# Two layers of a graph network on one core: P V made for two batches at once, and the small work of three layer norms divided anew

**Profile.** The page is one execution under the profiler, slowest core; times in us unless marked ns, Lnnn a source line. Parts: engine busy times, 40 slices in busy tenths (PEclk is TensorE's granted clock), DMA queues, the critical chain, the costliest instruction groups (busy, mean ns, idle before and its releaser), DMA issues.

```text
span 424.4 us, 14858 instructions
## 1 busy us (share of the span) xinstructions
PE 411.3 (97%) x4736; PEld 378.9 (89%) x4736; DVE 389.3 (92%) x2004; ACT 391.2 (92%) x1544; POOL 360.7 (85%) x461
## 2 busy tenths in 40 slices
PE   9999999999999999999999999999999999999784
PEld 8788999999999999999999999999999999898663
DVE  3898999999999999999999999999999999999985
ACT  4899999999999999999999999999999999989874
POOL 5778798888899888889988888988888897886975
PEclk9999999999999999999999999999999999999999
DMA  8801121122222112222211222221222110010012
GB/s 239 246 26 52 52 77 53 38 76 76 64 76 76 47 46 75 77 64 77 74 38 56 76 76 64 76 70 39 60 78 70 44 52 15 21 33 25 2 39 100
DMA packets 24829, 28.09 MB, mean 66 GB/s; under 512 B 2224, under 2 KB 20656, under 8 KB 24752
## 3 DMA queue, kind: packets, MB, share of 16 engines
q1 hardware_dynamic: 24752, 27.14, 21.6%
HBM read 18.74 MB, written 8.39 MB: 64 GB/s over the span
## 4 chain that ended last, share of the span: by engine, by line
PE 78%; ACT 8%; DVE 6%; POOL 4%; issue 3%; POOLq 0%; DVEq 0%; ACTq 0%
PE v_bank L1092 18%; PE kq_bank L1092 18%; PE w_bank L1092 9%; PE s_bank L1133 7%; PE oy_bank L1151 7%; PE kq_bank L1141 6%; PE v_bank L1141 5%; PE oy_bank L1167 5%; ACT probs L375 5%; DVE s_bank L707 1%; ACT probs_t L397 1%; PE w_bank L1085 1%; DVE x L758 1%; POOL x_bias L233 1%; POOL probs L187 1%
## 5 line engine op out<-in xcount | busy, mean ns | idle before, releaser
L375 ACT ACTIVATE probs<-s_bank,neg_max 128x128 f32<-128x128 f32 x512 | 187.7, 399 | 3.0 <-DVE neg_max L707 2.9
L187 POOL TENSOR_TENSOR probs<-probs,row_inv 128x512 f32<-128x512 f32 x128 | 134.4, 1051 | 3.8 <-DVE row_inv L715 3.6
L707 DVE CUSTOM_DVE_ANT_0 s_bank<-s_bank,block_add 128x128 f32<-128x128 f32 x512 | 135.0, 312 | 1.8 <-PE s_bank L1133 1.7
L375 ACT ACTIVATION_READ_ACCUMULATOR probs<-s_bank,neg_max 128x1 f32 x512 | 122.5, 239 | 0.0
L209 POOL TENSOR_TENSOR tu_rstd<-tu_mv,minus_half 128x2 f32<-128x2 f32 x60 | 42.7, 711 | 36.0 <-DVE tu_mv L754 34.1
L707 DVE DVE_READ_ACCUMULATOR2_ANT neg_max<- 128x1 f32 x512 | 72.5, 142 | 0.0
L1092 PE MATMUL kq_bank<-xt_hi,wqkv_hi 128*128 128x256 f32 x248 | 55.8, 306 | 0.5 <-ACT probs_t L397 0.3
L1092 PE MATMUL kq_bank<-xt_hi,wqkv_lo 128*128 128x256 f32 x248 | 49.7, 282 | 0.0
L1092 PE MATMUL kq_bank<-xt_lo,wqkv_hi 128*128 128x256 f32 x248 | 49.6, 281 | 0.0
L241 POOL TENSOR_TENSOR xb<-x_in,beta_b 128x256 f32<-128x256 f32 x64 | 46.9, 735 | 2.5 <-DMA x_in<-in_x 2.5
L226 POOL TENSOR_TENSOR o_rstd<-o_mv,minus_half 128x1 f32<-128x1 f32 x64 | 39.3, 613 | 9.9 <-DVE o_mv L737 9.8
(11 more groups left out here) (98 smaller groups left out, 1166.2 us busy)
## 6 DMA issues: line engine op xcount, KB each, us to landing
xt_in<-in_x_cols SPq DMA_DIRECT2D x32, 256.0 KB, 3.6
x_in<-in_x SPq DMA_DIRECT2D x32, 256.0 KB, 2.9
result<-out_sb SPq DMA_DIRECT2D x64, 128.0 KB, 2.4
wqkv<-in_L_gnn_w_qkv SPq DMA_DIRECT2D x3, 256.0 KB, 3.3
wproj<-in_L_gnn_w_proj SPq DMA_DIRECT2D x1, 256.0 KB, 5.0
wgnn<-in_L_gnn_weight SPq DMA_DIRECT2D x1, 256.0 KB, 8.0
b_proj_b<-in_L_gnn_b_proj SPq DMA_DIRECT2D x1, 128.0 KB, 5.6
beta_b<-in_L_gnn_ln_beta SPq DMA_DIRECT2D x1, 128.0 KB, 5.6
```

The lines of the kernel that those rows point to most:

```text
L187: nc.gpsimd.tensor_tensor(p, p, row_inv[:, b % SR, 2 * i:2 * i + 2, :, None].to_broadcast([128, 2, KC, N]), ALU.mult).then_inc(normed[i], 1)
L375: last = nc.scalar.activation(probs[:, b % PR, j, c], s_bank[j][:, D * (b % 2) + N * c:D * (b % 2) + N * c + N], ACT.Exp, bias=neg_max[:, ...
L707: last = nc.vector.tensor_tensor_reduce(out=s, in0=s, in1=block_add[:], scale=-SCALE, scalar=HUGE, op0=ALU.add, op1=ALU.min, accum_out=neg ...
```

**Old kernel.**

| | before |
|---|---|
| median of 3 runs | 426.58 us |
| the profiled execution | 426.23 us |
| its span | 424.4 us |
| TensorE matmul (PE) busy | 411.3 us, 97% |
| TensorE weight load (PEld) busy | 378.9 us, 89% |
| VectorE (DVE) busy | 389.3 us, 92% |
| ScalarE (ACT) busy | 391.2 us, 92% |
| GpSimd (POOL) busy | 360.7 us, 85% |
| PE, DVE, ACT, POOL busy in the 100 us from 200 to 300 | 100.00, 94.55, 96.37, 89.28 us |
| granted TensorE clock in that stretch | 1.00 |

**Reference program.**

```python
# for each batch, 8 heads of 32
q, k, v = split_heads(x @ w_qkv)
attn = softmax(where(adj == 0, -inf, q @ k.T * 32 ** -0.5))
o = merge_heads(attn @ v) @ w_proj + b_proj
t = x + o + (o - mean(o)) * rsqrt(var(o) + 1e-5) * gamma + beta
x1 = (t - mean(t)) / sqrt(var(t) + 1e-5)
u = x1 + (adj @ x1) @ w_gnn + b_gnn
out = (u - mean(u)) / sqrt(var(u) + 1e-5)
```

**Modification.** Five things change. `attend` makes P V for two batches in one go, in both halves of `oy_bank`, and one eviction makes the high part (and one subtraction the low part) for both. The factor 1 + gamma * rstd moves from ScalarE to GpSimd. In batches 1 to 57 the power of o is made in the instruction that makes the powers of t and u, which now has three columns. The sum with the bias of the projection goes to `o_sb` in SBUF, where its statistics, the multiplication by the factor and the addition of x then read it; before, they worked in `w_bank`, and the next projection waited for `t_made`, now for `o_made`. For even batches the variance of u comes from a sum of squares that ScalarE accumulates (`Square` with a last column that stands for eps), in place of `bn_stats` and `bn_aggr` on VectorE. All orders of calls are written anew: keys and queries are made two batches further ahead, head and tail differ too. The core of the diff; the orders of ScalarE, VectorE and GpSimd and the head and tail are left out (in the loop VectorE has `u_statistics` and `u_aggregate` once for two batches, GpSimd has two `o_factor` and no `o_power`, ScalarE one `o_high_part`, one `u_squares` and no `o_factor`):

```diff
-    XR, PR, VR, BR, SR, OR = 4, 4, 8, 8, 8, 4
+    XR, PR, VR, BR, SR, MR, OR = 4, 4, 8, 8, 8, 16, 4
...
-        minus_half = sb("minus_half", [128, 2])
+        minus_half = sb("minus_half", [128, 3])
...
-        o_mult = sb("o_mult", [128, PR, D])
+        o_sb, o_mult = sb("o_sb", [128, PR, D]), sb("o_mult", [128, PR, D])
...
+        u_sb, u_squared = sb("u_sb", [128, SR, D + 1]), sb("u_squared", [128, 2, D + 1])
+        tu_mv, tu_rstd = sb("tu_mv", [128, MR, 3, 2]), sb("tu_rstd", [128, MR, 3, 1])
...
             def tu_power(b):
                 if b == 0:
                     pool.wait_ge(raw_set, 7)
                 pool.wait_ge(t_moments, b + 1)
                 if b >= LATE:
-                    pool.wait_ge(u_moments, b - LATE + 1)
-                nc.gpsimd.tensor_tensor(tu_rstd[:, b % 8, :, 0], tu_mv[:, b % 8, :, 1], minus_half[:],
+                    u_moments_made(b - LATE)
+                if b + 1 < ALONE:
+                    pool.wait_ge(o_moments, b + 2)
...
+                nc.gpsimd.tensor_tensor(tu_rstd[:, b % MR, :, 0], tu_mv[:, b % MR, :, 1], minus_half[:],
                                         ALU.pow).then_inc(tu_rstd_made, 1)
...
+            def o_factor(b):
+
+                if b == 0:
+                    pool.wait_ge(gamma_in, 16)
+                if 0 < b < ALONE:
+                    pool.wait_ge(tu_rstd_made, b)
+                    rstd = tu_rstd[:, (b - 1) % MR, 2]
+                else:
+                    pool.wait_ge(o_rstd_made, max(b - ALONE + 1, 0) + 1)
+                    rstd = o_rstd[:, b % SR]
+                nc.gpsimd.tensor_scalar(o_mult[:, b % PR], gamma_b[:], rstd, 1.0, ALU.mult, ALU.add).then_inc(o_mult_made, 1)

...
             def o_high_part(b):
-                act.wait_ge(pv_done, b + 1)
-                nc.scalar.activation(o_t_hi[:, b % PR], oy_bank[:, 0:D].rearrange("p (c n) -> p c n", c=KC),
-                                     ACT.Copy).then_inc(ot_hi_made, 1)
+                act.wait_ge(pv_done, b + 2)
+                nc.scalar.activation(o_t_hi[:, b % PR:b % PR + 2], oy_bank[:].rearrange("p (a c n) -> p a c n", a=2, c=KC),
+                                     ACT.Copy).then_inc(ot_hi_made, 2)
...
-            def o_factor(b):
-                if b == 0:
-                    act.wait_ge(gamma_in, 16)
-                act.wait_ge(o_rstd_made, b + 1)
-                nc.scalar.activation(o_mult[:, b % PR], gamma_b[:], ACT.Copy, bias=1.0, scale=o_rstd[:, b % SR]).then_inc(o_mult_made, 1)
...
+            def u_squares(b):
+                if b == 0:
+                    act.wait_ge(raw_set, 4)
+                    act.wait_ge(last_set, 1)
+                if b >= 4:
+                    act.wait_ge(squares_made, b // 2 - 1)
+                act.wait_ge(u_made, b + 1)
+                nc.scalar.activation(u_squared[:, b // 2 % 2], u_sb[:, b % SR], ACT.Square, scale=float(D) ** -0.5,
+                                     accum_out=tu_mv[:, (b + LATE) % MR, 1, 1:2]).then_inc(squares_made, 1)
...
             def o_low_part(b):
-                dve.wait_ge(ot_hi_made, b + 1)
-                low_part(o_t_lo[:, b % PR], oy_bank[:, 0:D].rearrange("p (c n) -> p c n", c=KC), o_t_hi[:, b % PR], ot_lo_made)
+
+                dve.wait_ge(ot_hi_made, b + 2)
+                nc.vector.tensor_tensor(o_t_lo[:, b % PR:b % PR + 2], oy_bank[:].rearrange("p (a c n) -> p a c n", a=2, c=KC),
+                                        o_t_hi[:, b % PR:b % PR + 2].bitcast(F32), ALU.subtract).then_inc(ot_lo_made, 2)
...
-                nc.vector.tensor_tensor(w_bank[:, 0:D], w_bank[:, 0:D], b_proj_c[:], ALU.add).then_inc(o_made, 1)
+                nc.vector.tensor_tensor(o_sb[:, b % PR], w_bank[:, 0:D], b_proj_c[:], ALU.add).then_inc(o_made, 1)

             def o_statistics(b):
                 dve.wait_ge(o_made, b + 1)
-                nc.vector.bn_stats(o_raw[:, b % SR, 0:6], w_bank[:, 0:D]).then_inc(o_stats, 1)
+                nc.vector.bn_stats(o_raw[:, b % SR, 0:6], o_sb[:, b % PR]).then_inc(o_stats, 1)

             def o_aggregate(b):
                 dve.wait_ge(o_stats, b + 1)
-                nc.vector.bn_aggr(o_mv[:, b % SR], o_raw[:, b % SR]).then_inc(o_moments, 1)
+                dest = tu_mv[:, (b - 1) % MR, 2] if 0 < b < ALONE else o_mv[:, b % SR]
+                nc.vector.bn_aggr(dest, o_raw[:, b % SR]).then_inc(o_moments, 1)

             def scale_o(b):
                 dve.wait_ge(o_mult_made, b + 1)
-                nc.vector.tensor_tensor(w_bank[:, 0:D], w_bank[:, 0:D], o_mult[:, b % PR], ALU.mult).then_inc(o_scaled, 1)
+                nc.vector.tensor_tensor(o_sb[:, b % PR], o_sb[:, b % PR], o_mult[:, b % PR], ALU.mult).then_inc(o_scaled, 1)

             def add_x(b):
                 dve.wait_ge(o_scaled, b + 1)
                 dve.wait_ge(x_added, b + 1)
-                nc.vector.tensor_tensor(t_sb[:, b % SR], w_bank[:, 0:D], xb[:, b % BR], ALU.add).then_inc(t_made, 1)
+                nc.vector.tensor_tensor(t_sb[:, b % SR], o_sb[:, b % PR], xb[:, b % BR], ALU.add).then_inc(t_made, 1)

...
             def u_aggregate(b):
-                dve.wait_ge(u_stats, b + 1)
-                nc.vector.bn_aggr(tu_mv[:, (b + LATE) % 8, 1], u_raw[:, b % SR]).then_inc(u_moments, 1)
+                dve.wait_ge(u_stats, b // 2 + 1)
+                nc.vector.bn_aggr(tu_mv[:, (b + LATE) % MR, 1], u_raw[:, b % SR]).then_inc(u_moments, 1)
...
             def attend(b):
-                pe.wait_ge(pt_made[0], b + 1)
-                pe.wait_ge(pt_made[1], b + 1)
-                pe.wait_ge(v_made, b + 1)
-                for c in range(KC):
+
+                pe.wait_ge(pt_made[0], b + 2)
+                pe.wait_ge(pt_made[1], b + 2)
+                pe.wait_ge(v_made, b + 2)
+                for a, c in itertools.product(range(2), range(KC)):
                     for j in range(HC):
                         first = 32 * (HC * c + j)
-                        last = nc.tensor.matmul(oy_bank[32 * j:32 * j + 32, c * N:c * N + N], v_sb[:, b % VR, first:first + 32],
-                                                probs_t[:, b % PR, j, c], start=True, stop=True)
-                last.then_inc(pv_done, 1)
+                        last = nc.tensor.matmul(oy_bank[32 * j:32 * j + 32, D * a + N * c:D * a + N * c + N],
+                                                v_sb[:, (b + a) % VR, first:first + 32],
+                                                probs_t[:, (b + a) % PR, j, c], start=True, stop=True)
+                last.then_inc(pv_done, 2)

...
             for t in range(8, B - 6, 2):
-                pe.wait_ge(pt_made[0], t - 3)
-                k_or_q(t, 0)
-                pe.wait_ge(ot_lo_made, t - 4)
+                pe.wait_ge(o_made, t - 5)
+                project(t - 5)
+                pe.wait_ge(pt_made[1], t - 3)
+                transform(t - 8)
+                pe.wait_ge(yt_lo_made, t - 7)
                 aggregate(t - 7)
-                k_or_q(t, 1).then_inc(kq_done, 1)
-                pe.wait_ge(v_made, t + 1)
-                transpose_probs(1, v_bank, t - 4)
-                pe.wait_ge(t_made, t - 5)
-                project(t - 5)
-                pe.wait_ge(kq_made, t + 1)
-                transpose_probs(0, kq_bank, t - 3)
-                pe.wait_ge(pt_made[1], t - 3)
-                transform(t - 7)
+                pe.wait_ge(kq_made, t + 2)
+                transpose_probs(0, kq_bank, t - 2)
+                pe.wait_ge(u_made, t - 7)
+                transpose_probs(1, v_bank, t - 3)
+                scores_of(t, 2)
                 pe.wait_ge(yt_lo_made, t - 6)
                 attend(t - 4)
-                pe.wait_ge(pt_made[0], t - 2)
-                k_or_q(t + 1, 0)
-                pe.wait_ge(u_made, t - 6)
-                values_of(t + 1)
-                k_or_q(t + 1, 1).then_inc(kq_done, 1)
+                pe.wait_ge(pt_made[0], t - 1)
+                k_or_q(t + 2, 0)
+                pe.wait_ge(pt_made[1], t - 2)
+                values_of(t + 2)
+                k_or_q(t + 2, 1).then_inc(kq_done, 1)
+                pe.wait_ge(o_made, t - 4)
+                project(t - 4)
+                pe.wait_ge(v_made, t + 3)
+                transform(t - 7)
+                pe.wait_ge(kq_made, t + 3)
+                transpose_probs(0, kq_bank, t - 1)
                 pe.wait_ge(ot_lo_made, t - 3)
                 aggregate(t - 6)
-                pe.wait_ge(v_made, t + 2)
-                transpose_probs(1, v_bank, t - 3)
-                pe.wait_ge(t_made, t - 4)
-                project(t - 4)
-                pe.wait_ge(kq_made, t + 2)
-                transpose_probs(0, kq_bank, t - 2)
-                pe.wait_ge(pt_made[1], t - 2)
-                transform(t - 6)
-                pe.wait_ge(yt_lo_made, t - 5)
-                attend(t - 3)
-                scores_of(t, 2)
-                pe.wait_ge(u_made, t - 5)
-                values_of(t + 2)
...
```

(247 more changed lines are left out.)

898 lines of the change are left out of this document (352 added, 546 removed).

**Effect.** New time over old: 1.0672, so slower.

The changed kernel takes 455.16 us (median of 4 runs, 454.11 to 456.77) against 426.54 us before (median of 4 runs): the ratio is 1.0672, with a 95% interval of 1.0638 to 1.0706. It is 28.6 us slower.

A forecast was written before the change was run, and what follows sets the result against it. TensorE was taken to bound the steady loop. Saving 0.3 us a pair gives 7.5 us over 25 turns; with 3 us back for waits, head and tail, 426.6 - 7.5 + 3 = 422 us, 80% range 415 to 432.

The forecast's parts named there:

- the waits: In the loop, four VectorE instructions a pair with both inputs in SBUF lose 0.2 to 0.4 us each against GpSimd.
- The other side that the prediction gave: Mutual waits cost both engines 0.45 us or more each; VectorE or GpSimd sets 12.7 us a pair, 434 us; slower 0.39.
- VectorE's room: In the loop, VectorE loses statistics of 0.41 us and an aggregate of about 0.2 us; waits eat most of that.
- What TensorE saves: One P V for two batches saves a 0.20 us gap and about 0.1 us of switch: 12.1 us a pair, not 12.4.
- The factor on GpSimd: GpSimd loses two powers of 0.62 us, gains two factors of 0.45 to 0.6 us, stays near 11 us a pair.
- ScalarE's square: In the loop, ScalarE gains one square of about 0.8 us with its accumulator; ScalarE comes to about 11.5 us a pair.
- Head and tail: The longer pipeline's head and tail, where the pair's two P V wait for the later batch, cost 1 to 2 us.

**Why the prediction was wrong.**

The prediction said 422 us, faster, with a range of 415 to 432 us; the kernel took 455.16 us against 426.54 us.

**The main cause.** The change puts o in SBUF, so that two VectorE instructions for each batch, o times the factor and plus x, have both inputs there. Such an instruction and GpSimd's instructions shut each other out: in the loop each of them began while a GpSimd instruction ran and ended 0.28 us behind the end of it. GpSimd is busy for nine tenths of the time. With nothing but these two instructions replaced by statistics of the same size with one SBUF input, behind the same waits (a kernel that leaves out the multiplication and the addition), the changed kernel took 422.86 us, 32.3 us less; and with nothing but o's place changed, the kernel before took 448.37 us, 21.7 us more. The Trainium skill (SBUF — State Buffer, section "SBUF: two separate sides") states an exclusive lock between a VectorE instruction with two SBUF inputs and a GpSimd instruction that reads SBUF. The traces agree: 1175 and 621 ns against 418 ns for the same shape with one input in PSUM.

**The step that failed is the size of this term, the waits.** The prediction named them, from one subtraction in the early loop that took 1.16 us, but put them at 0.2 to 0.4 us an instruction and counted them, with the longer head and tail, as 3 us in all. That subtraction, of 512 elements a partition, ended 0.55 us behind the GpSimd instruction in which it began; the loop's instructions, of 256, ended 0.28 us behind theirs. So what such an instruction costs follows from how long GpSimd's instruction still runs when it comes, and the ones that they met here took 0.9 to 1.45 us. Measured were 0.73 us more for the multiplication (1175 against 444 ns) and 0.20 us more for the addition, 0.47 us on average, or 1.9 us a pair. Its own figures did not give 3 us either: four waits of 0.3 us on a VectorE that it put at 11.15 us a pair (11.75 less 0.6) make 12.35 us, 0.25 us above its 12.1, and that is 6 us over 25 turns before any head and tail. GpSimd was to lose 0.3 us each time; it lost about 0.17 us (its multiplications 42 ns, its additions 169 and 86 ns on average, four and four a pair). The other side that the prediction gave, waits of 0.45 us or more with VectorE or GpSimd at 12.7 us a pair and 434 us in all, had the right cause and the right mean, and still too short a loop: 11.15 and four times 0.45 us are 12.95 us, and measured were 13.27 us.

**VectorE's room was overrated, too.** The prediction let VectorE lose 0.6 us a pair of u's statistics and hoped to fit the waits under 12.1 us. With one-input instructions VectorE was busy for 94.2% of 12.11 us, which is 11.4 us, only 0.3 us under the 11.75 us of the kernel before (94.55% of 12.43). One reason is the normalisation of t, which rose from 414 to 502 ns, twice a pair, in that run without two-input instructions. So 0.7 us were free under 12.11 us, and 1.9 us came: 11.4 + 1.9 is 13.3 us, which is the loop of the changed kernel. On an engine that is full, all beyond the room goes into the loop: 25 turns x (13.27 - 12.43) us is 21 us of the 28.6.

**What TensorE saves was right.** The prediction gave 0.3 us a pair for making P V once for two batches in place of twice, 12.1 us in place of 12.43. With one-input instructions, so that TensorE sets the loop, it took 12.11 us. The timeline of the weight loads of that kernel (start, length, and in brackets the idle time ahead) shows one gap of 0.20 us behind 32 loads of P V, where before one stood behind each 16:

```profile
203.45 0.81 PEld L1157 LDWEIGHTS oy_bank<-probs_t,v_sb 128*32 128x32 f32 x32
...
204.46 0.30 PEld L1097 LDWEIGHTS kq_bank<-xt_hi,wqkv_hi 128*128 128x128 f32 x2 [0.20 <-issue]
```

The two switches into P V, 0.13 us each before, fell away as well, and one gap of 0.16 us ahead of the scores came new; together that is the 0.3 us. This gain exists, but behind a full VectorE it is worth nothing.

**ScalarE and GpSimd.** The factor on GpSimd took 480 ns, within the 0.45 to 0.6 us that the prediction gave. The power of three columns took 857 ns where that of two had 712, which the prediction had not counted; with one-input instructions GpSimd was busy for 11.5 us a pair, not 11. ScalarE's square took 411 ns and its accumulator 192 ns, 0.6 us and not 0.8. None of these set the loop: ScalarE was busy for 89 us in 100, GpSimd for 91.

**Head and tail were underrated.** The prediction gave 1 to 2 us for both, as the P V of a pair waits for the later batch. In the profiled execution the head lost 5.4 us to the scores of batches 8 and 9, and for another reason. GpSimd's new order puts the high part of x of pair 4, whose transfer lands late, ahead of the first multiplication of the probabilities; it waited 8.15 us, and TensorE stood idle for 5.33 us. With the high parts of pairs 4 and 5 and the low part of pair 4 moved behind the first four multiplications the time fell to 449.38 us, 5.8 us less, and the scores of batches 8 and 9 began 2.2 us earlier than before the change; with only the first multiplication moved ahead it fell by 1.5 us, as the wait moved to the next ones. The order of these calls stands in the changed kernel, but the prediction did not follow it. How much the head loses also differs between executions: in the kernel with one-input instructions, which has the same calls there, the transfer had landed by 19.71 us and not 21.39, and the scores of batches 8 and 9 began 2.9 us late. By the two medians (5.8 us less, of which 2.2 us are a gain on the kernel before) the head's loss is about 3.6 us, an estimate. Behind batch 57 another 5.0 us were lost; with one-input instructions 73.7 us remain from there to the end against 76.9, so 3.2 us of the 5.0 go with the two-input instructions and 1.8 us with the new tail.

What stays open: a kernel with the whole arithmetic, the new orders and o in PSUM was not tried. The new orders let TensorE write the next projection while VectorE still works on o, so `w_bank` would have to be free for both. That the rest of the change is worth 3.7 us (422.86 against 426.54) is shown only with the multiplication and the addition left out.

**What to carry to other kernels.**

Before a tensor moves from PSUM to SBUF to free a bank, count the VectorE instructions that then have both inputs in SBUF, and look at which GpSimd instruction each of them will meet: in the loop of the changed kernel it lasted until that one's end and 0.28 us more. With GpSimd busy for nine tenths of the time that was 0.47 us more for each in the changed kernel and 0.37 us in the kernel before with o moved alone, four times in a pair for which VectorE had 0.7 us to spare. Look for such waits in the mean length of an instruction against others of its shape, not in idle times, as a waiting VectorE is shown as busy (99.7%). In a hand-written order, a call that waits for a transfer is to stand behind the calls that need none.

**What the runs showed of the hardware that was not expected.**

- TensorE's clock. After TensorE had stood idle from about 19 to 24.4 us in the head of the changed kernel, its granted clock was 0.50, that is 1.2 GHz, from 24.3 to 28 us (the last column but two):

```profile
core 0: us, PE busy (x) PEld busy (x) DVE busy (x) ACT busy (x) POOL busy (x), PEclk, DMA share, GB/s
...
19.00:22.00 3.00, 0.04 (x1) 0.00 (x0) 1.03 (x4) 1.68 (x7) 0.61 (x2) 1.00 0.17 61
22.00:24.30 2.30, 0.00 (x0) 0.00 (x0) 0.00 (x0) 0.00 (x0) 2.30 (x4) 0.70 0.00 2
24.30:26.00 1.70, 1.63 (x16) 1.33 (x20) 0.00 (x0) 0.51 (x1) 1.70 (x3) 0.50 0.00 0
26.00:28.00 2.00, 2.00 (x31) 1.77 (x28) 0.38 (x3) 0.09 (x1) 2.00 (x3) 0.50 0.28 75
```

  The four transposes at its start took 1.08 us together, against 0.60 us in the steady loop. So an idle time in the head can cost more than its length. With GpSimd's head in the other order the granted clock was 1.00 throughout 20 to 40 us.
- GpSimd and VectorE seem to stand in each other's way also where no VectorE instruction of the loop has two SBUF inputs. In the changed kernel with one-input instructions the normalisation of t, which has one tensor input and its output in SBUF, took 502 ns on average against 414 ns before the change, and this is for the most part a mean of two cases (start, length):

```profile
206.37 0.38 DVE L780 TENSOR_SCALAR x<-t_sb,tu_mv,tu_rstd 128x256 f32<-128x256 f32 x1
...
206.47 1.44 POOL L202 TENSOR_TENSOR xt_lo<-xt_in,xt_hi 128x512 fp32r<-128x512 f32 x1
...
211.58 0.48 POOL L241 TENSOR_SCALAR o_mult<-gamma_b,tu_rstd 128x256 f32<-128x256 f32 x1
...
211.59 0.61 DVE L780 TENSOR_SCALAR x<-t_sb,tu_mv,tu_rstd 128x256 f32<-128x256 f32 x1
```

  It took 0.61 us where it began with GpSimd's factor, which the change put there, and ended 0.14 us after it; in the other batch it took 0.38 us. And GpSimd's subtraction for the low part of x took 1431 ns on average in that kernel against 1294 ns before: 21 of its 22 from 100 to 380 us began while a normalisation ran, and the one that did not took 1286 ns. The traces show this meeting; no run takes it away, so its price in the loop is not shown.
